# Edge tables of a graph transformer kernel: type codes written first, weight and count sums added in a second series

## The chip, the cores and the metric

The kernel is one launch on one core of one Trainium2 chip. The metric is the device time of that launch in microseconds (us). Engines are named as in the profile: PE (matmul), PEld (its weight load), DVE (vector), ACT (scalar), POOL (GpSimd), SP (issues most DMAs).

## The reference, cut to what matters

384 nodes with 1024 features pass four pairs of a graph layer and a feed-forward layer, each on a layer norm of x and each added to x. The edge list has 12,672 entries (99 tiles of 128), each with a source, a destination, a type and a weight. Three things are computed from it, for each cell (source, destination) of a 384 x 384 matrix:

- for the attention of the first graph layer, the type of the *last* edge of that cell chooses a weight that is added to the scores; cells with no edge are masked;
- for the second and third graph layers, the *number* of edges in the cell;
- for the fourth graph layer, the *sum of the edge weights* in the cell.

```
mask = full(-inf).at[src, dst].set(softplus(type_weights)[edge_type - 1])     # layer 1: last edge wins
attn = softmax(q2 @ k2.T * scale + mask);  x += (attn @ v2) @ wo.T + bo
...                                                                           # fp6-quantised ffn
deg = segment_sum(1, dst); msg = norm * alpha * x[src]; segment_sum(msg, dst) # layers 2, 3: counts
...
w_out = segment_sum(edge_weight, src); w_in = segment_sum(edge_weight, dst)   # layer 4: weight sums
```

## The kernel before, in words

**Projections.** Six square 1024 x 1024 weights come first: wq, wk, wiq, wv, wik, wiv; then attention; then wo. Each weight is four 1 MB pieces in four `raw` slots and eight *units* of 1024 columns. For each unit ACT rounds the raw values to fp32r (`w_hi`, L340), DVE subtracts to get the rest (`w_lo`, L345), and PE does three matmuls (L350 to L352). There are four `w_hi`/`w_lo` buffers, so unit u can be split only when PE is done with unit u-4 (`unit_used`). In code, `hi_upto(u)` and `lo_upto(u)` issue all splits up to unit u. DVE also does the feed-forward weight's quantisation, 176 steps in a fixed order (L386 to L406, the same eleven steps again and again): after each split it does `pace` of them; what is left is done ahead of wo's second evacuation (L1298).

**Edges.** During wq, wk and wiq, PE and DVE compare the keys of each tile's 128 edges (`compare_group`, L1133; groups of three tiles), and for batches of groups (`BATCHES`, issued at the units `BATCH_UNIT`) DVE works out per edge: its cell (duplicates within a tile but the last go to a spare cell), the summed weight, the count and the type code (`edge_batch`, L1146 to L1153). POOL then scatters each tile with one indirect DMA that *adds* 12 bytes per edge (weight, count, code) into one of three DRAM tables `edge_tab`, round robin (L671). Within a table each DMA waits until the one before has landed. A code is a float whose exponent grows by enough from tile to tile of a table that the largest code survives the sum. The three tables are zeroed first (L520, 1.7 MB each).

**Reading them back.** SP waits for all 99 scatters and for the split of all wiv units, since seven of the nine table tiles (128 x 384 x 3) lie in the `raw` slots (L553). `mask_rows(nt)` on DVE (L1214 to L1221) takes the largest code of the three tables and selects the mask row tile; `chunk_scores(0)` needs `mask_rows(0)`. DVE does ten quantisation steps ahead of it.

**Attention** runs in 24 chunks (8 head pairs x 3 row tiles), PE, DVE and ACT handing each other tiles: scores (L1891), mask and maximum (L1231), exp (L801), shares (L1240, L1241), transposes (L1902), and once per three chunks the values (L1926) and their split (L795, L1255). In the first four chunks PE also *merges* the tables: `merge(i)`, six times three identity matmuls that sum weights or counts of the three tables in PSUM (L1913), which ACT copies to `w_out` and `counts` (L809). All four wo pieces are loaded when the merges are done, and wo's first four units are split at chunk 13 (ACT, L340) and 15 (DVE, L345). `w_out` is stored to DRAM and read back for the fourth graph layer.

**After attention**: wo, layer norm 1, quantisation of its output, the ffn matmuls (L1971), then layer norm 2. Its square root on ACT (L735) is `layer_std(2)`; then come the transposes of `counts` on PE (L1980), degrees on DVE (L1334, L1335), w1 and the second graph layer. Each engine runs its instructions in program order, so an ACT wait placed ahead of `layer_std(2)` holds layer norm 2.

## Time and profile before

| | us |
|---|---|
| median of 3 runs (lowest, highest) | 2109.74 (2106.18, 2113.78) |
| the profiled execution: its time, its span | 2110.2, 2108.4 |
| PE busy, share of the span | 1863.9, 88% |
| DVE busy | 1436.9, 68% |
| ACT busy | 1027.3, 49% |
| POOL busy | 207.6, 10% |

The mean granted clock of TensorE is 0.939 of full speed. In the profile, busy time is counted by engine; times count from the first instruction, and what one engine waited for is given in brackets behind an arrow. The chain of waits is the chain of work that ended last, followed back: a piece that stands in it had to end for the span to end when it did. The time of the execution is 1.8 us above its span. The profile after the first 600 us is a mixture of experts, two more graph layers and a grouped feed-forward layer, in which PE is the busy engine and nothing of the edge tables is near the chain.

### The profile page before, as it was taken

What the parts mean: (1) busy time and instruction counts of PE and PEld (TensorE: products, weight loads), DVE (VectorE), ACT (ScalarE), POOL (GpSimd) and SP (SyncE); (2) the same over time, 40 slices, a digit from 0 to 9 for tenths busy, and PEclk for the clock granted to TensorE, in tenths of its full rate; (3) what the DMA queues carried; (4) which work ended last, traced back from release to release, by engine and by line L of the source; (5) the groups of instructions that cost most, each with busy time, mean ns of one, the idle gap of its engine ahead of it and who ended that gap; (6) DMA issues with size and microseconds to landing.
All of it is one profiled execution on the core that took longest, in us unless ns stands there. A gap on an engine that the chain in (4) does not pass through costs nothing.

```text
span 2108.4 us, 24823 instructions
## 1 busy us (share of the span) xinstructions
PE 1863.9 (88%) x8429; PEld 1341.6 (64%) x8429; DVE 1436.9 (68%) x2214; ACT 1027.3 (49%) x1582; POOL 207.6 (10%) x138
## 2 busy tenths in 40 slices
PE   7999758778859999999999999987697769999998
PEld 6999523545547777777777777766496635555553
DVE  6878547794357989898889888984543775344252
ACT  3233226322116888888878878872242213334241
POOL 1788800000000000000000000000000000000000
PEclk9999879989779999999999999998799878999999
DMA  9644233202017999999999999983032116999997
GB/s 371 150 107 115 1 112 120 80 0 78 19 40 278 353 368 346 372 352 369 354 341 364 358 352 341 368 329 130 21 120 91 81 60 231 402 378 402 363 372 293
DMA packets 104622, 494.55 MB, mean 235 GB/s; under 512 B 26760, under 2 KB 29704, under 8 KB 60256
## 3 DMA queue, kind: packets, MB, share of 16 engines
q1 hardware_dynamic: 85600, 481.64, 59.8%
q0 software_dynamic: 17504, 11.66, 3.9%
q8 instruction: 47, 0.77, 0.2%
q10 hardware_dynamic: 1440, 0.23, 0.1%
q14 instruction: 31, 0.25, 0.0%
HBM read 477.73 MB, written 15.75 MB: 234 GB/s over the span
## 4 chain that ended last, share of the span: by engine, by line
PE 57%; DMA 16%; DVE 14%; issue 6%; ACT 4%; POOL 3%; ACTq 0%; SPq 0%; POOLq 0%; DVEq 0%
PE bank L350 12%; PE bank L351 12%; PE bank L352 12%; PE bank L2208 7%; DMA raw<-in_c_fc 6%; DMA edge_tab<-vals,cell 4%; DVE w_lo L345 3%; POOL edge_tab L671 3%; DMA raw<-in_w_up 3%; PE bank L1971 2%; ACT w_hi L340 2%; PE bank L2016 2%; DMA raw<-in_c_proj 1%; DVE w_lo L487 1%; PE bank L1758 1%
## 5 line engine op out<-in xcount | busy, mean ns | idle before, releaser
L345 DVE TENSOR_TENSOR w_lo<-raw,w_hi 128x1024 fp32r<-128x1024 f32 x616 | 724.7, 1222 | 188.4 <-ACT w_hi L340 175.6
L340 ACT ACTIVATE w_hi<-raw 128x1024 fp32r<-128x1024 f32 x612 | 626.0, 1054 | 387.4 <-PE bank L352 336.7
L350 PE MATMUL bank<-w_hi,hid_hi 128*120 128x512 f32 x512 | 211.2, 413 | 7.9 <-DVE w_lo L345 7.0
L350 PE MATMUL bank<-w_hi,xe_hi 128*120 128x512 f32 x512 | 205.3, 401 | 7.9 <-DVE w_lo L345 5.2
L351 PE MATMUL bank<-w_lo,xe_hi 128*120 128x512 f32 x512 | 202.3, 395 | 0.0
L352 PE MATMUL bank<-w_hi,xe_lo 128*120 128x512 f32 x512 | 202.2, 395 | 0.0
L351 PE MATMUL bank<-w_lo,hid_hi 128*120 128x512 f32 x512 | 201.9, 394 | 0.0
L352 PE MATMUL bank<-w_hi,hid_lo 128*120 128x512 f32 x512 | 201.9, 394 | 0.0
L487 DVE TENSOR_TENSOR w_lo<-raw,w_hi 128x1024 fp32r<-128x1024 f32 (+1 forms) x92 | 98.7, 1098 | 129.1 <-ACT w_hi L482 129.1
L671 POOL DMA_INDIRECT edge_tab<-vals,cell x99 | 170.4, 1721 | 86.7 <-DVE vals L1153 43.2
L2208 PE MATMUL bank<-raw,act_sb 128*64 128x512 f32 (+1 forms) x704 | 162.6, 615 | 12.0 <-DVE x_res L1538 10.6
L482 ACT ACTIVATE w_hi<-raw 128x1024 fp32r<-128x1024 f32 (+1 forms) x96 | 90.3, 963 | 165.6 <-DMA raw<-in_w_up 99.4
L350 PE MATMUL bank<-w_hi,pair_hi 128*128 128x512 f32 x312 | 126.6, 406 | 20.8 <-DVE pair_lo L1651 11.3
L350 PE MATMUL bank<-pair_hi,w_hi 128*128 128x384 f32 x384 | 132.0, 344 | 8.8 <-DVE pair_lo L1079 6.5
L351 PE MATMUL bank<-pair_lo,w_hi 128*128 128x384 f32 x384 | 130.4, 340 | 0.0
L352 PE MATMUL bank<-pair_hi,w_lo 128*128 128x384 f32 x384 | 130.4, 339 | 0.0
L351 PE MATMUL bank<-w_lo,pair_hi 128*128 128x512 f32 x312 | 125.4, 402 | 0.0
L352 PE MATMUL bank<-w_hi,pair_lo 128*128 128x512 f32 x312 | 125.3, 402 | 0.0
L350 PEld LDWEIGHTS bank<-w_hi,hid_hi 128*120 128x120 f32 x512 | 92.8, 181 | 49.1 <-DVE w_lo L345 27.3
L2208 PEld LDWEIGHTS bank<-raw,act_sb 128*64 128x64 f32 (+1 forms) x704 | 49.7, 141 | 111.5 <-issue 99.4
L350 PEld LDWEIGHTS bank<-w_hi,xe_hi 128*120 128x120 f32 x512 | 93.3, 182 | 39.5 <-DVE w_lo L345 11.5
L352 PEld LDWEIGHTS bank<-w_hi,xe_lo 128*120 128x120 f32 x512 | 93.3, 182 | 26.0
(366 smaller groups left out, 2817.2 us busy)
## 6 DMA issues: line engine op xcount, KB each, us to landing
raw<-in_c_fc SPq DMA_DIRECT2D x128, 1024.0 KB, 6.2
raw<-in_c_proj SPq DMA_DIRECT2D x128, 1024.0 KB, 7.0
raw<-in_w_down SPq DMA_DIRECT2D x80, 1024.0 KB, 9.2
raw<-in_w_up SPq DMA_DIRECT2D x40, 1024.0 KB, 10.4
raw<-in_w SPq DMA_DIRECT2D x10, 1024.0 KB, 5.2
edge_tab<-zero_tab SPq DMA_DIRECT2D x3, 1729.5 KB, 22.8
tab<-edge_tab SPq DMA_DIRECT2D x9, 576.0 KB, 8.3
raw<-in_wq SPq DMA_DIRECT2D x4, 1024.0 KB, 12.0
```

The source lines that it names most:

```text
L340: act.activation(w_hi[u % SPL][:], raw[n % RAW][:, u % 2, :], ACT.Copy).then_inc(hi_done, 1)
L345: dve.tensor_tensor(w_lo[u % SPL][:, 0:w], raw[(u // 2) % RAW][:, u % 2, 0:w], w_hi[u % SPL][:, 0:w].bitcast(F32), ALU.subtract).then_inc( ...
L350: pe.matmul(o, lh, rh, start=start, stop=False)
L351: pe.matmul(o, lh, rl, start=False, stop=False)
L352: return pe.matmul(o, ll, rh, start=False, stop=stop)
L482: act.activation(w_hi[u % SPL][:, 0:w], self.raw(g, v), ACT.Copy).then_inc(hi_done, 1)
L487: dve.tensor_tensor(w_lo[u % SPL][:, 0:w], self.raw(g, v), w_hi[u % SPL][:, 0:w].bitcast(F32), ALU.subtract).then_inc(lo_done, 1)
L671: pool.indirect_dma_start(edge_tab[r], bass.IndirectOffsetOnAxis(ap=cell[:, t:t + 1].bitcast(U32), axis=0), vals[:, t, :], None, bounds_ch ...
L1758: ins = pe.transpose(bank[kt][:, nt * P:(nt + 1) * P], src[:, nt, kt * P:(kt + 1) * P], ident[:])
L1971: ins = pe.matmul(bank[4 + 2 * (i % 2) + h][:], xdT[:, kt, nt * P:(nt + 1) * P], wf[:, kt, h * HALF:(h + 1) * HALF], start=(kt == 0), stop ...
L2016: ins = pe.matmul(bank[3 * (r % 2) + dt][:], g_m[r % 2][:, st, dt * P:(dt + 1) * P], gnn[:, st, :], start=(st == 0), stop=(st == NT - 1))
L2208: ins = pe.matmul(bank[4 + h][m, :], act_sb[j % 2][0:r, t * P + k * (P // 2):t * P + (k + 1) * (P // 2)], raw3[n % SLOTS3][0:r, k, h * HAL ...
```

## The change

- `edge_tab` (three values per cell) becomes two sets of three tables: `code_tab` (one value, 0.6 MB each) and `sum_of` (two values, 1.15 MB each). Zeroing is the same number of bytes: `code_tab` first, then two pieces of wk, then `sum_of` and the small tables, the other wk pieces, and only then the 4 MB `wf`.
- POOL scatters 99 tiles of codes by plain indirect writes (no add), then 99 tiles of weights and counts by adding indirect DMAs; then two DMAs add the tables `sum_of[1]` and `sum_of[2]` to `sum_of[0]`, DRAM to DRAM, one after the other.
- Batches are (0,2), (2,6), (6,14), (14,24), (24,33) at units 2, 4, 8, 13, 18; the first two stand ahead of the other work of their unit. Quantisation at pace 2 starts at unit 7 instead of 4.
- Codes are read to tiles of their own (`ctab`), so SP no longer waits for the split of wiv; wo is loaded before them.
- The merges and the store of `w_out` are gone. `sum_of[0]` is read after attention into `w_cnt`; ACT copies the counts out of it ahead of `layer_std(2)`. It is read again, strided, for the fourth graph layer.
- wo's first four units are split during wiv: three by DVE ahead of wiv's second evacuation (with four quantisation steps behind each), the fourth after it (none). ACT splits all four ahead of its table load for exp.

```diff
-EXP0 = 12
+EXP0 = 4
 TABS = 3
 PER = ET // TABS
-BATCHES = ((0, 4), (4, 12), (12, 22), (22, PER))
-BATCH_UNIT = (3, 7, 12, 18)
-MERGES = {0: (0,), 1: (1, 2), 2: (3, 4), 3: (5,)}
+BATCHES = ((0, 2), (2, 6), (6, 14), (14, 24), (24, PER))
+BATCH_UNIT = (2, 4, 8, 13, 18)
+QUANT_UNIT = 7
...
-            sp.dma_start(edge_tab[r].rearrange("(p n) o -> p (n o)", p=P).rearrange("p (k n) -> p k n", k=3),
-                         zero_tab[:].unsqueeze(1).broadcast_to([P, 3, TABLE // P])).then_inc(sem("edge_zero"), 16)
+            sp.dma_start(code_tab[r].rearrange("(p n) o -> p (n o)", p=P), zero_tab[:]).then_inc(sem("edge_zero"), 16)
         for i in range(2):
             load(PIECE["wk"] + i, a["wk"][i])
-        sp.dma_start(wf[:], a["wf"].rearrange("(t p) c -> p t c", p=P)).then_inc(wf_in, 16)
+        for r in range(TABS):
+            sp.dma_start(sum_of[r].rearrange("(p n) o -> p (n o)", p=P).rearrange("p (k n) -> p k n", k=2),
+                         zero_tab[:].unsqueeze(1).broadcast_to([P, 2, TABLE // P])).then_inc(sem("tab_zero"), 16)
         for tab in (row_tab, sum_tab):
             sp.dma_start(tab[N:N + P, :], zero_tab[:, 0:D]).then_inc(sem("tab_zero"), 16)
         for i in range(2, SQ):
             load(PIECE["wk"] + i, a["wk"][i])
+        sp.dma_start(wf[:], a["wf"].rearrange("(t p) c -> p t c", p=P)).then_inc(wf_in, 16)
...
-        sp.wait_ge(lo_done, unit_of("wiv") + 8)
+        square("wo", a["wo"])
         sp.wait_ge(unit_used, unit_of("wv") + 8)
         for r in range(TABS):
             sp.wait_ge(sem(f"edge_added{r}"), 16 * PER)
         for nt in range(NT):
             for r in range(TABS):
-                sp.dma_start(tabs[TABS * nt + r][:],
-                             edge_tab[r][nt * P * N:(nt + 1) * P * N, :].rearrange("(p n) o -> p n o", p=P)) \
+                sp.dma_start(ctab[r][:, nt, :],
+                             code_tab[r][nt * P * N:(nt + 1) * P * N, :].rearrange("(p n) o -> p (n o)", p=P)) \
                     .then_inc(sem(f"tab_in{nt}"), 16)
-        sp.wait_ge(sem("merged"), 2 * NT)
-        sp.wait_ge(sem("codes_merged"), NT)
-        square("wo", a["wo"])
-        for nt in range(NT):
-            sp.dma_start(w_tab[nt * P * N:(nt + 1) * P * N, :].rearrange("(p n) o -> p (n o)", p=P), w_out[nt][:]) \
-                .then_inc(sem("w_stored"), 16)
         for i in range(2):
             load(PIECE["w1"] + i, a["w1"][i])
         sp.wait_ge(sem("s_ready"), 2 * CHUNKS)
-        sp.wait_ge(sem("w_stored"), 16 * NT)
         sp.dma_start(x[:], a["x"].rearrange("(t p) c -> p t c", p=P)).then_inc(x_in, 16)
         sp.wait_ge(dve_evac, DVE_EVAC.after("wiv"))
         sp.dma_start(brow[0][:], a["bf"].partition_broadcast(P)).then_inc(sem("bf_in"), 16)
+        sp.wait_ge(sem("sums_added"), 32)
+        sp.wait_ge(pe_bank, PE_BANK.after("to"))
+        sp.dma_start(w_cnt[:], sum_of[0][0:CELLS, :].rearrange("(t p n) o -> p t n o", p=P, n=N)) \
+            .then_inc(sem("cnt_in"), 16)
...
-                    pool.indirect_dma_start(edge_tab[r],
+                    pool.indirect_dma_start(code_tab[r],
                                             bass.IndirectOffsetOnAxis(ap=cell[:, t:t + 1].bitcast(U32), axis=0),
-                                            vals[:, t, :], None, bounds_check=TABLE - 1, compute_op=ALU.add) \
+                                            code_val[:, t:t + 1], None, bounds_check=TABLE - 1) \
                         .then_inc(sem(f"edge_added{r}"), 16)
+        pool.wait_ge(sem("tab_zero"), 16 * (TABS + 2))
+        for i in range(PER):
+            for r in range(TABS):
+                t = table_tile(i, r)
+                pool.wait_ge(sem(f"edge_added{r}"), 16 * (PER + i))
+                pool.indirect_dma_start(sum_of[r],
+                                        bass.IndirectOffsetOnAxis(ap=cell[:, t:t + 1].bitcast(U32), axis=0),
+                                        vals[:, t, :], None, bounds_check=TABLE - 1, compute_op=ALU.add) \
+                    .then_inc(sem(f"edge_added{r}"), 16)
+        pool.wait_ge(sem("edge_added0"), 32 * PER)
+        for r in range(1, TABS):
+            pool.wait_ge(sem(f"edge_added{r}"), 32 * PER)
+            if r > 1:
+                pool.wait_ge(sem("sums_added"), 16 * (r - 1))
+            pool.dma_start(sum_of[0].rearrange("(p n) o -> p (n o)", p=P),
+                           sum_of[r].rearrange("(p n) o -> p (n o)", p=P), accum_op=ALU.add, max_dma_last_dim=8192) \
+                .then_inc(sem("sums_added"), 16)
...
-        hi_upto(unit_of("wiv") + 8)
+        hi_upto(unit_of("wo") + 4)
...
-            for i in MERGES.get(c, ()):
-                act.wait_ge(sem("merge_pe"), i + 1)
-                act.activation(counts[:, i // 2, :] if i % 2 else w_out[i // 2][:], bank[7][:, 0:N], ACT.Copy) \
-                    .then_inc(sem("merged"), 1)
-            if c == 13:
-                hi_upto(unit_of("wo") + 4)
...
+        act.wait_ge(sem("cnt_in"), 16)
+        for nt in range(NT):
+            act.activation(counts[:, nt, :], w_cnt[:, nt, :, 1], ACT.Copy).then_inc(sem("counts_in"), 1)
...
+            if u in BATCH_UNIT[:2]:
+                for s in (2 * u - 2, 2 * u - 1):
+                    compare_group(s)
+                edge_batch(BATCH_UNIT.index(u))
...
+        def before_wiv(h):
+
+            if h:
+                lo_upto(unit_of("wo") + 3)
+
+        n_stage("wiv", add_bias(v2, brow[0]), before=before_wiv, ahead=False)
+        pace[0] = 0
+        lo_upto(unit_of("wo") + 4)
+        pace[0] = 4
...
-            if c == 6:
-                dve.wait_ge(sem("merged"), 2 * NT)
...
-            if c == 15:
-                pace[0] = 0
-                lo_upto(unit_of("wo") + 4)
-                pace[0] = 4
...
+        dve.wait_ge(sem("counts_in"), NT)
...
-        def merge(i):
-
-            nt, f = i // 2, i % 2
-            pe.wait_ge(sem(f"tab_in{nt}"), 16 * TABS)
-            if i:
-                pe.wait_ge(sem("merged"), i)
-            for r in range(TABS):
-                ins = pe.matmul(bank[7][:, 0:N], ident[:], tabs[TABS * nt + r][:, :, f], start=(r == 0),
-                                stop=(r == TABS - 1))
-            ins.then_inc(sem("merge_pe"), 1)
...
+        pe.wait_ge(sem("counts_in"), NT)
```

## Rows read from the trace of the kernel before

**Rows 1.** The chain of waits at the end of the scatters: start us, us, what.

```profile
263.64 6.41 DMA tab<-edge_tab
270.15 0.68 DVE code L1214
```

**Rows 2.** POOL's indirect DMAs: page row (busy, mean, idle); us, times waited; min/median/max ns.

```profile
L671 POOL DMA_INDIRECT edge_tab<-vals,cell x99 | 170.4, 1721 | 86.7 <-DVE vals L1153 43.2
...
  DMA edge_tab<-vals,cell: 17.3, 12
...
L679 POOL DMA_INDIRECT x_rows<-row_tab,slot_tok x9: 1072/1507/2041, 620.6 to 1332.7; - x9
...
L697 POOL DMA_INDIRECT sum_tab<-y_sb,slot_tok x8: 1713/1765/1852, 739.4 to 1417.1; - x8
```

**Rows 3.** POOL in order of time: start, us, what, [idle before <- releaser].

```profile
47.34 1.77 POOL L671 DMA_INDIRECT edge_tab<-vals,cell  x1 [43.18 <-DVE vals L1153]
...
57.47 1.56 POOL L671 DMA_INDIRECT edge_tab<-vals,cell  x1 [4.63 <-DMA edge_tab<-vals,cell]
...
63.86 1.54 POOL L671 DMA_INDIRECT edge_tab<-vals,cell  x1 [0.30 <-issue]
...
124.84 2.38 POOL L671 DMA_INDIRECT edge_tab<-vals,cell  x1 [0.30 <-issue]
```

**Rows 4.** DVE in order of time, units 2 and 3 of wq.

```profile
36.77 1.22 DVE L345 TENSOR_TENSOR w_lo<-raw,w_hi 128x1024 fp32r<-128x1024 f32 x1
...
45.20 0.17 DVE L1146 SCALAR_TENSOR_TENSOR vals<-dead,ti 128x12 f32<-128x12 f32 x1
```

**Rows 5.** ACT in order of time around the end of wiv, and at layer norm 2.

```profile
229.16 1.06 ACT L340 ACTIVATE w_hi<-raw 128x1024 fp32r<-128x1024 f32 x1 [3.13 <-PE bank L352]
230.24 1.28 ACT L728 ACT_TABLE_LOAD   x1
...
245.88 1.62 ACT L776 ACTIVATE sel_a<-ones,type_sp 128x384 f32<-128x384 f32 x3 [14.15 <-issue]
...
496.04 0.20 ACT L735 ACTIVATE std<-vpe 128x3 f32<-128x3 f32 x1 [16.75 <-DVE vpe L1062]
```

**Rows 6.** DVE in order of time, from wiv's second evacuation to its last step before the mask.

```profile
245.84 1.89 DVE L1197 TENSOR_TENSOR v<-bank,bias_row 128x512 f32<-128x512 f32 x3 [10.12 <-PE bank L352]
...
249.87 0.69 DVE L404 TENSOR_TENSOR wq_t<-wq_t,wq_t 128x512 f32<-128x512 f32 x1
...
254.64 0.69 DVE L400 SCALAR_TENSOR_TENSOR wf<-wq_t,wf 128x512 f32<-128x512 f32 x1
```

**Rows 7.** The merges' matmuls (busy us, mean ns), then DVE's scores of chunks 2 and 6.

```profile
L1913 PE MATMUL bank<-tab,ident 128*128 128x384 f32 x36 | 20.1, 703 | 1.3 <-ACT counts L809 1.3
...
286.37 0.55 DVE L1231 CUSTOM_DVE_ANT_0 att_s<-bank,att_mask 128x384 f32<-128x384 f32 x1
...
315.01 0.55 DVE L1231 CUSTOM_DVE_ANT_0 att_s<-bank,att_mask 128x384 f32<-128x384 f32 x1
```

**Rows 8.** The chain of waits: the values of head pairs 1, 2, 4 and 5.

```profile
324.32 2.09 PE bank L1926 x12
...
332.94 2.08 PE bank L1926 x12
...
355.80 3.17 PE bank L1926 x12
...
365.52 2.09 PE bank L1926 x12
```

**Rows 9.** DVE in order of time: one quantisation step beside POOL's scatters, one without.

```profile
219.37 0.79 DVE L396 TENSOR_SCALAR wq_t<-wq_t 128x512 f32<-128x512 f32 x1
...
418.07 0.43 DVE L396 TENSOR_SCALAR wq_t<-wq_t 128x512 f32<-128x512 f32 x1
```

**Rows 10.** DMA issues: what, queue, KB each, median us from issue to landing.

```profile
row_tab<-xn POOLq DMA_DIRECT2D x1, 1536.0 KB, 5.7
...
sum_tab<-y_sb,slot_tok POOLq DMA_INDIRECT x8, 10.0
```

More of the change, by code:

```diff
@@ L132, in new @@
         return place(name, region(int(np.prod(shape[1:])) * size), shape, dt)
-    RAW_AT = region(RAW * 8 * D)
-    raw = [place(f"raw{i}", RAW_AT + 8 * D * i, [P, 2, D], F32) for i in range(RAW)]
+    raw = [new(f"raw{i}", [P, 2, D], F32) for i in range(RAW)]
     w_hi = [new(f"w_hi{i}", [P, D], F32R) for i in range(SPL)]
@@ L216, in program @@
     code = place("code", XR + 9216, [P, N], F32)
-    vals = place("vals", XR + 10752, [P, ET, 3], F32)
-    w_out = [place(f"w_out{i}", KEYS + 1536 * i, [P, N], F32) for i in range(NT)]
+    code_val = place("code_val", XR + 10752, [P, ET], F32)
+    vals = new("vals", [P, ET, 2], F32)
     zero_tab = place("zero_tab", PB[2], [P, TABLE // P], F32)
@@ L223, in program @@
     bit_1 = place("bit_1", PB[1] + 1536 * 7, [P, N], I32)
-    tabs = [place(f"tab{j}", RAW_AT + 4608 * j if j < 7 else PB[0] + 4608 * (j - 7), [P, N, 3], F32)
-            for j in range(NT * TABS)]
+    ctab = [place(f"ctab{r}", at, [P, NT, N], F32) for r, at in enumerate((PB[0], PB[0] + 4608, KEYS))]
+    w_cnt = place("w_cnt", PA[2], [P, NT, N, 2], F32)
+    w_cnt3 = place("w_cnt3", WF + 9216, [P, NT, N, 2], F32)
     q2T = place("q2T", F0, [P, KT, N], F32)
@@ L241, in program @@
     proj_b = place("proj_b", WF + 16384, [EXPERTS, D], F32)
-    down_b = place("down_b", WF + 20480, [EXPERTS, D], F32)
+    down_b = place("down_b", WF + 28672, [EXPERTS, D], F32)
     gnn = place("gnn", PA[2], [P, NT, HALF], F32)
@@ L264, in program @@
     give_t = place("give_t", PB[0] + 8192, [P, N], F32)
-    ct = place("ct", WF + 24576, [P, NT, N], F32)
+    ct = place("ct", WF + 24064, [P, NT, N], F32)
     h2 = place("h2", PA[1], [P, NT, D], F32)
@@ L273, in program @@
     ksq = [place(f"ksq{i}", WF + 3072 + 1536 * i, [P, N], F32) for i in range(2)]
-    vtmp = [place(f"vtmp{i}", WF + 14336 + 2048 * i, [P, HALF], F32) for i in range(3)]
+    vtmp = [place(f"vtmp{i}", WF + 18432 + 2048 * i, [P, HALF], F32) for i in range(3)]
     wtmat = place("wtmat", WF, [P, NT, N], F32)
     wt_t = place("wt_t", WF + 4608, [P, NT, N], F32)
-    wt_u = place("wt_u", WF + 9216, [P, NT, N], F32)
+    wt_u = place("wt_u", WF + 18432, [P, NT, N], F32)
     ew_parts = new("ew_parts", [P, ET, 4], BF16)
@@ L290, in program @@
     sum_tab = nc.dram_tensor("sum_tab", [N + P, D], F32, kind="Internal").ap()
-    edge_tab = [nc.dram_tensor(f"edge_tab{r}", [TABLE, 3], F32, kind="Internal").ap() for r in range(TABS)]
-    w_tab = nc.dram_tensor("w_tab", [CELLS, 1], F32, kind="Internal").ap()
+    code_tab = [nc.dram_tensor(f"code_tab{r}", [TABLE, 1], F32, kind="Internal").ap() for r in range(TABS)]
+    sum_of = [nc.dram_tensor(f"sum_of{r}", [TABLE, 2], F32, kind="Internal").ap() for r in range(TABS)]
     raw3 = [raw[(PIECE["ffn3"] + i) % RAW] for i in range(RAW)] \
-        + [place(f"raw3_{i}", WF + o, [P, 2, D], F32) for i, o in enumerate((0, 8192, 24576))] \
+        + [place(f"raw3_{i}", WF + o, [P, 2, D], F32) for i, o in enumerate((0, 8192, 16384))] \
         + [place("raw3_3", PB[2], [P, 2, D], F32)]
@@ L1145, in edge_batch @@
             dve.wait_ge(sem("key_cmp"), end)
-            dve.scalar_tensor_tensor(out[:, :, 2], part(dead), 0.0, part(ti1).bitcast(F32), ALU.is_equal, ALU.mult)
+            dve.scalar_tensor_tensor(part(code_val), part(dead), 0.0, part(ti1).bitcast(F32), ALU.is_equal, ALU.mult)
             link(dve.tensor_scalar(part(alive), part(dead), 0.0, None, ALU.is_equal))
@@ L1162, in key_unit @@
             for s in (2 * u - 2, 2 * u - 1):
-                if 0 <= s < PER:
+                if 0 <= s < PER and u not in BATCH_UNIT[:2]:
                     compare_group(s)
-            if u in BATCH_UNIT:
+            if u in BATCH_UNIT[2:]:
                 edge_batch(BATCH_UNIT.index(u))
@@ L1200, in _ @@
         dve.wait_ge(in_small, 16 * SMALL_LOADS)
-        n_stage("wiv", add_bias(v2, brow[0]), ahead=False)
+        def before_wiv(h):
[5 more added lines that the diff above has]
+        pace[0] = 4
         link(dve.memset(att_mask[:], -BIG * SCORE_LIFT))
@@ L1210, in mask_rows @@
         def mask_rows(nt):
-            t0, t1, t2 = [tabs[TABS * nt + r][:, :, 2] for r in range(TABS)]
+            t0, t1, t2 = [ctab[r][:, nt, :] for r in range(TABS)]
             dve.wait_ge(sem(f"tab_in{nt}"), 16 * TABS)
@@ L1674, in _ @@
         dve.wait_ge(sem("wt_in_sbuf"), 16)
-        link(dve.tensor_reduce(col["wout"][:], wtmat[:], AX.X, ALU.add))
+        link(dve.tensor_reduce(col["wout"][:], w_cnt3[:, :, :, 0], AX.X, ALU.add))
         dve.wait_ge(pe_bank, PE_BANK.after("win"))
@@ L1936, in _ @@
             turn_shares(c)
-            for i in MERGES.get(c, ()):
-                merge(i)
             if c >= 4 and c % NT == 1:
@@ L2268, in _ @@
         for st in range(NT):
-            ins = pe.matmul(bank[3][:, 0:N], ones[:], wtmat[:, st, :], start=(st == 0), stop=(st == NT - 1))
+            ins = pe.matmul(bank[3][:, 0:N], ones[:], w_cnt3[:, st, :, 0], start=(st == 0), stop=(st == NT - 1))
         ins.then_inc(pe_bank, 1)
```

11 lines of the change are left out of this document (4 added, 7 removed).

## The prediction

> **What bounds the kernel now.** The counts by stage come first: from wiv's end to the first attention transposes PE stands still. DVE gets wiv's last result at 245.8 us [rows 6], yet the mask's first instruction starts at 270.15, directly behind the load of the tables, which itself waited for the last of 99 scatters [rows 1]. So POOL's series sets the start of attention. Its row shows why: 170.4 us of issuing, 17.3 us of waiting for an earlier DMA of the same table, 26.2 us between instructions [rows 2]. It began at 47.34, released by DVE's first batch [rows 3]. Then the chain of waits runs through merges (20.1 us of PE [rows 7]) and, in the middle of attention, through wo's splits, where one step of two head pairs takes 22.9 us [rows 8]. What has to be seen is that the new second series takes as long as the old one, and that its result, the counts, is needed at layer norm 2, whose square root stood at 496.04 [rows 5]. Two clocks have to be added up: the chain's and POOL's.
>
> **The codes' end.** The first batch now stands behind unit 2's comparisons, which ended where the split at 36.77 began [rows 4]; from a batch's start to POOL's first issue took 45.20 to 47.34, 2.1 us [rows 3, 4]. First issue: 39.0, or 8.3 earlier. While start-up loads run, one round of three tables took 10.1 us, 47.34 to 57.47 [rows 3]; the same bytes are moved now, so I count two such rounds: the seventh issue is at 58, where it was at 63.86. From there 31 rounds took 63.86 to 261.3, 6.4 us each. What does a plain write cost POOL? The trace has none of 4 bytes. Its nearest rows are gathers without an add, 120 rows in 1.07 us at the least, against scatters that add, 1.71 for 120 rows at the least [rows 2] and 1.54 for these 128 [rows 3]. Bounds: 1.07 and 1.54. I take 1.1, since the add is what tells the rows apart, so a round of POOL's is about 4.8 with gaps and disturbance. But a landing under load took 4 to 7 us, so I take 5.3 a round: 58 + 31 x 5.3 = 222 us for the last issue. With the other bound it is 58 + 31 x 6.4 = 255.
>
> **The mask's start.** Codes are loaded behind wo's last piece, by about 240 if they end at 222, so DVE is late next. One wiv unit takes 4.17 us (four from the split at 229.16 to 245.84 [rows 5, 6]). wo's third unit can be split by ACT at 241.7, by DVE from 242.9 for 1.2; four quantisation steps at 0.55 follow (ten of them ran from 249.87 to 255.33 [rows 6]), to 246.3. The evacuation, 1.9, ends at 248.2, 0.5 late; the fourth split and the mask's clearing end at 250.6. ACT meanwhile has one more split (1.06), the table load (1.28) and 0.2, which were hidden before, and then the 3.2 of the selections [rows 5]: 251.7. DVE then needs 0.7 and the ten steps, 5.5: the mask starts at 258.0 instead of 270.15. **Gain 12.1** (with the late codes 255.4 + 1.5 landing + 5 load = 262, gain 8). Reading codes without a stride I count at nothing.
>
> **Attention.** Without merges, chunk 2's scores at 286.37 and chunk 6's at 315.01 [rows 7] lie four chunks apart at the steady 8.62 per three (324.32 to 332.94 [rows 8]): 11.5 instead of 28.6. **Gain 17.1.** The next two steps of pairs took 22.86 instead of 17.24, and the one after 9.72 instead of 8.62 [rows 8]; both excesses hold wo's splits, now paid in wiv. **Gain 6.7.** POOL is now active beside attention: a quantisation step that took 0.43 alone took 0.79 once beside it [rows 9]. If DVE's 48 share instructions all paid 0.36, it would be 17 us; most steps beside POOL paid little, so I take **2 lost**; a gain is excluded.
>
> **Quantisation.** Pace 2 starts three units later, 6 steps fewer; three wo units in wiv carry 12 more. So 6 fewer are left at the end of wo, where DVE alone is in the chain: 6 x 0.55, **gain 3.3**. The early units' DVE work moves by less than a unit and PE waits for none of it; the later 4 MB load is asked for only at unit 7. The sum on the chain is 12.1 + 17.1 + 6.7 + 3.3 - 2 = **37.2 us**.
>
> **The counts.** 99 adding scatters start at 222. One costs (170.4 + 26.2) / 99 = 1.99 us without table waits [rows 2]; bounds 1.85 undisturbed and 2.68 with the 2.38 of the disturbed issue [rows 3], so 183 to 265. I take 2.05, nearest to the mean: 203, to 425, landed 426.5. Then two adds of 1.15 MB from DRAM to DRAM, which the trace does not have. A plain store of 1536 KB from POOL took 5.7; the adding scatter of 480 KB took 10.0 under full load [rows 10], which by size would be 24. Bounds 4.3 and 24; I take 9, twice the plain bytes: 444.5. SP's issue and 1.15 MB load, 0.5 + 5.7, and three copies on ACT, 1.5: 452.2. SP is held until the adds are done; behind that wait are two expert pieces and small loads needed far later, at layer norm 2 or beyond. The square root is due at 496.0 - 37.2 = 458.8: hidden, by 6.6 us. This is the weakest place of the forecast: every microsecond beyond goes straight onto the chain, as layer norm 2 is queued behind ACT's wait. The size moved is the same as before in the fourth graph layer but for a doubled load, ready long ahead.
>
> The Trainium skill, "DMA: Bandwidth & Descriptors", section "Anatomy of one DMA — SWDGE (gpsimd) path", gives a DMA 2.0 us and its bytes at 436 GB/s: by that an add would be 4.7 us as an estimate, and the slack 15 instead of 6.6; it says nothing of the add's second read.
>
> **The rivals.** (1) *Plain writes cost POOL as much as adds.* For it: the work is the same 128 indices; against it: the gathers. Codes end at 255.4, counts at 255.4 + 203 + 27.2 = 485.6, ahead of 496.0 by 10.4: 2100 us. Chance 0.24. (2) *Slower than before: DVE starves POOL.* The issue at 124.84 took 2.38 beside DVE [rows 3]; attention and the quantisation behind it keep DVE busy all through the second series. At 2.68 each, 265 us from 222: counts at 514, 18 late: 2128. It decides from 2.49 per scatter on, (496.0 - 452.2) / 99 above 2.05. The mean of a stretch with DVE as busy was 1.99, which speaks against it. Chance 0.07. (3) *The DRAM adds take 24 each*: counts at 482, 2096; chance 0.10. (4) *DVE pays the 17 in attention*: 37.2 + 2 - 17 = 22 gained, 2088; chance 0.07. (5) *The first series does not get shorter at all*, as landings set it: last code at 261, counts at 491, 2105; chance 0.04. The forecast has 0.48.
>
> For rival 2 the Trainium skill, "SBUF — State Buffer", section "Who interferes with whom", has a rule: a DVE instruction in a two-port mode and a GpSimd instruction lock each other out fully, whoever starts second waits. By this the share instructions would hold scatters back; the 2.38 row agrees, the mean of all rows says that few are hit.
>
> **The numbers.** The profiled execution took 2110.2, 0.5 above the median of the runs; 2110.2 - 37.2 = 2073.0, the likeliest case. Its own range is 2063 (attention without idle early chunks, nothing lost to POOL) to 2080 (a few us of late counts). Stretched over rivals 1, 3 and 4 and values between the two prices of a plain write it is 2063 to 2103, leaving out rivals 2 and 5 and some tails. About 0.3%, 6.3 us, can be told from no change: faster 0.87, within 0.06 (rival 5 and the worst of 1), slower 0.07 (rival 2).
>
> **What would show it.** POOL's rows of the first series: about 1.1 us each and an end near 222. The mask's first instruction near 258, with a quantisation step right ahead of it, not a DMA. The values of head pairs 8.6 apart from the first on. The second series' scatters near 1.75 busy, an end near 425, two adds near 9. The wait of `layer_std(2)` still for DVE's variance; if it is for the count copies or their DMA, the forecast fails at POOL's clock, and the rows say whether by the writes, the scatters or the adds.

## The result, and the profile after

| | before | after |
|---|---|---|
| median (lowest, highest), first comparison | 2111.76 (2106.18, 2117.55), 4 runs | 2079.53 (2074.09, 2089.4), 4 runs |
| second comparison | 2112.85 (2104.19, 2117.95), 11 runs | 2077.17 (2066.47, 2086.24), 6 runs |
| the profiled execution, its span | 2110.2, 2108.4 | 2074.09, 2072.4 |

The ratio is 0.9852, 95% interval 0.9805 to 0.99, and 0.9841 (0.981 to 0.9872) in the second comparison: some 32 to 36 us shorter by the medians, 31 to 34 by the ratios. The interval is that of the ratio. In what follows "the root" is the square root of layer norm 2 on ACT (`layer_std(2)`), and a transfer's "landing" is the end of it.

**POOL.** The page's rows of its two series and of the additions (busy, mean ns | idle before), then two lines from the list of DMA issues (KB, median us):

```profile
L679 POOL DMA_INDIRECT sum_of<-vals,cell x99 | 167.5, 1692 | 36.8 <-issue 29.3 <-DMA sum_of<-vals,cell 7.6
L670 POOL DMA_INDIRECT code_tab<-code_val,cell x99 | 109.9, 1110 | 106.0 <-DMA code_tab<-code_val,cell 51.2 <-DVE vals L1166 32.6 <-issue 22.2
...
L688 POOL DMA_DIRECT2D sum_of<-sum_of x2 | 2.5, 1246 | 8.5 <-DMA sum_of<-sum_of 8.5
```

```profile
sum_of<-sum_of POOLq DMA_DIRECT2D x2, 1153.0 KB, 9.3
w_cnt<-sum_of SPq DMA_DIRECT2D x2, 1152.0 KB, 5.4
```

A scatter that adds still costs POOL what it did, 1.69 us against 1.72 [rows 2]; a plain one costs 1.11. The first series waited 51.2 us for landings, three times what it did before [rows 2]: POOL is no longer what sets its pace. In order of time on POOL (start, us, what, idle before), the first code, an early sum, the last sum and the two additions:

```profile
36.74 1.24 POOL L670 DMA_INDIRECT code_tab<-code_val,cell  x1 [32.57 <-DVE vals L1166]
...
295.12 1.55 POOL L679 DMA_INDIRECT sum_of<-vals,cell  x1 [0.30 <-issue]
...
422.04 2.32 POOL L679 DMA_INDIRECT sum_of<-vals,cell  x1 [0.30 <-issue]
423.83 1.58 POOL L688 DMA_DIRECT2D sum_of<-sum_of  x1
433.95 0.91 POOL L688 DMA_DIRECT2D sum_of<-sum_of  x1 [8.55 <-DMA sum_of<-sum_of]
```

**The mask's start.** DVE in order of time, with the split of wo's fourth unit, the clearing of the mask, the last quantisation step and the mask:

```profile
250.13 1.89 DVE L1214 TENSOR_TENSOR v<-bank,bias_row 128x512 f32<-128x512 f32 x3
251.94 1.26 DVE L345 TENSOR_TENSOR w_lo<-raw,w_hi 128x1024 fp32r<-128x1024 f32 x1
253.39 1.02 DVE L1228 MEMSET att_mask<- 128x1152 f32 x1 [0.19 <-issue]
255.81 0.71 DVE L1231 COPY_PREDICATED att_mask<-ident,type_sp 128x128 f32<-128x128 int32 x3 [1.40 <-ACT sel_b L792]
...
261.83 0.25 DVE L390 RECIPROCAL q_rec<-wf_scale 128x16 f32<-128x16 f32 x1
262.12 0.56 DVE L1239 TENSOR_TENSOR code<-ctab,ctab 128x384 f32<-128x384 f32 x1
```

No DMA stands in front of the mask any more [rows 1]: DVE waits 1.40 us for ACT's selections and from there works through its ten quantisation steps to the mask.

**Attention:** DVE's scores of chunks 2 and 6, which answer to [rows 7]:

```profile
278.10 0.55 DVE L1256 CUSTOM_DVE_ANT_0 att_s<-bank,att_mask 128x384 f32<-128x384 f32 x1
...
287.54 0.55 DVE L1256 CUSTOM_DVE_ANT_0 att_s<-bank,att_mask 128x384 f32<-128x384 f32 x1
```

They are 9.4 us apart instead of 28.6, and from there the head pairs follow each other in 8.6 to 8.8 us.

**Layer norm 2:** ACT in order of time, the copies of the counts and the square root, which answers to the last of [rows 5]:

```profile
448.55 1.44 ACT L853 ACTIVATE counts<-w_cnt 128x384 f32<-128x384 f32 x3 [6.52 <-DMA w_cnt<-sum_of]
...
458.87 0.20 ACT L751 ACTIVATE std<-vpe 128x3 f32<-128x3 f32 x1 [8.80 <-DVE vpe L1075]
```

The root still waits for DVE's variance. The copies end at 449.99, 8.9 us ahead of it: that is the slack of the counts.

**Where the 36.0 us of the two spans come from**, by points that exist in both. Units are counted from wq's first, which is 0: the split of unit 47 is wiv's last, 52 is wo's fifth, 59 the last of w1's four, and 60 the first of the experts' weights, which ACT can split when PE is done with w1's first.

| stretch | before | after | change |
|---|---|---|---|
| start to ACT's split of unit 47 | 229.16 | 233.23 | +4.07 |
| to the mask's first instruction | 40.99 | 28.89 | -12.10 |
| to the split of unit 52 | 114.72 | 88.95 | -25.77 |
| to the split of unit 59 | 29.28 | 29.29 | 0 |
| to the root of layer norm 2 | 81.89 | 78.51 | -3.38 |
| to the split of unit 60 | 15.15 | 15.15 | 0 |
| to the end | 1597.21 | 1598.38 | +1.17 |

**The first two rows belong together.** In the kernel before, POOL's series sets the mask, so a chain that reached unit 47 some 4 us later would have been hidden there. Taken from the start, the mask came 8.0 us earlier (262.12 against 270.15). And where the mask stood before depends on the execution: experiment 5 runs the edge tables of the kernel before unchanged, and its last scatter ended at 255.1 instead of 261.3. DVE's first instruction of the mask, before and in experiment 5:

```profile
270.15 0.66 DVE L1214 TENSOR_TENSOR code<-tab,tab 128x384 f32<-128x384 f32 x1 [14.81 <-DMA tab<-edge_tab]
```

```profile
264.45 0.66 DVE L1213 TENSOR_TENSOR code<-tab,tab 128x384 f32<-128x384 f32 x1 [3.70 <-DMA tab<-edge_tab]
```

There it started 29.87 us behind unit 47, only 1.0 more than in the changed kernel. Two executions do not tell which is the usual one, so the gain at the mask is 8.0 us in this pair of profiles and open beyond it.

**The stretch from the mask to unit 52 varies as well.** The same kernel executed again (experiment 11) took 91.50 us for it instead of 88.95: chunks 2 and 6 were 10.4 apart instead of 9.4, and from DVE's scores of chunk 23 to unit 52 it took 15.4 instead of 13.9, for the same 58 matmuls at a lower granted clock. In the windows (stretch, busy time and count of each engine, PEclk, DMA share, GB/s), the changed kernel and the same again:

```profile
337.14:351.07 13.93, 10.80 (x58) 6.66 (x57) 5.39 (x17) 4.33 (x12) 8.37 (x6) 1.00 0.56 153
```

```profile
338.28:353.69 15.41, 12.34 (x58) 7.26 (x57) 5.14 (x17) 4.32 (x13) 10.38 (x7) 0.89 0.51 138
```

**The first 4.07 us** belong to no step of the change. The windows of 60 to 130 us, before and after, have a granted clock of 1.00 and 0.93:

```profile
60.00:130.00 70.00, 65.05 (x509) 62.69 (x508) 55.37 (x199) 20.42 (x28) 54.03 (x33) 1.00 0.51 110
```

```profile
60.00:130.00 70.00, 65.06 (x482) 62.68 (x481) 52.66 (x194) 18.36 (x24) 42.72 (x40) 0.93 0.37 120
```

In the execution after, matmuls of 128x384 that start 0.18 us apart turn into ones 0.32 apart for about 3.2 us, at 41.1, 65.0, 88.8 and 112.8, each about 1 us after PE came back from the 1.6 us for which it waits for DVE's `pair_lo`. The clock is at the lower of its two levels there. On PE in order of time:

```profile
63.95 0.42 PE L350 MATMUL bank<-pair_hi,w_hi 128*128 128x384 f32 x1 [1.65 <-DVE pair_lo L1092]
64.21 0.34 PE L351 MATMUL bank<-pair_lo,w_hi 128*128 128x384 f32 x1
...
65.28 0.52 PE L350 MATMUL bank<-pair_hi,w_hi 128*128 128x384 f32 x1
65.60 0.52 PE L351 MATMUL bank<-pair_lo,w_hi 128*128 128x384 f32 x1
```

Before, the same waits are in the trace and the clock stays. Each stretch costs 1.55 us against before, 6.2 in all; a start-up that was 2.1 us quicker gives part of it back.

### The profile page after: what moved, and what is told of

Read it like the earlier page. It is cut to its first block, busy times and chain, and to the rows that moved or that the text cites. A ratio compares the mean times of both kernels' runs of the same rounds, so it can differ in the third digit from the quotient of the medians.

```text
span 2072.4 us, 24954 instructions
## 1 busy us (share of the span) xinstructions
PE 1852.8 (89%) x8393; PEld 1342.2 (65%) x8393; DVE 1439.0 (69%) x2221; ACT 1027.9 (50%) x1579; POOL 315.2 (15%) x239
## 4 chain that ended last, share of the span: by engine, by line
PE 71%; DVE 13%; DMA 9%; ACT 3%; issue 3%; ACTq 0%; SPq 0%; DVEq 0%; POOLq 0%
PE bank L350 17%; PE bank L352 16%; PE bank L351 16%; PE bank L2214 7%; DMA raw<-in_c_fc 4%; DMA raw<-in_w_up 3%; DVE w_lo L345 3%; PE bank L1976 2%; PE bank L2022 2%; ACT w_hi L340 1%; PE bank L1778 1%; PE bank L2141 1%; DVE w_lo L487 1%; PE bank L2259 1%; PE bank L1933 1%
## 5 line engine op out<-in xcount | busy, mean ns | idle before, releaser
L679 POOL DMA_INDIRECT sum_of<-vals,cell x99 | 167.5, 1692 | 36.8 <-issue 29.3
L670 POOL DMA_INDIRECT code_tab<-code_val,cell x99 | 109.9, 1110 | 106.0 <-DMA code_tab<-code_val,cell 51.2
```

The costliest lines, as they stand in the source:

```text
L670: pool.indirect_dma_start(code_tab[r], bass.IndirectOffsetOnAxis(ap=cell[:, t:t + 1].bitcast(U32), axis=0), code_val[:, t:t + 1], None, bo ...
L679: pool.indirect_dma_start(sum_of[r], bass.IndirectOffsetOnAxis(ap=cell[:, t:t + 1].bitcast(U32), axis=0), vals[:, t, :], None, bounds_chec ...
```

## The experiments

All are variants of the changed kernel but one. "Ratio" is the time over that of the kernel before, measured beside it, with its 95% interval. The two medians of the changed kernel lie 2.4 us apart, and those of the kernel before range from 2107.2 to 2112.9, so the verdicts rest on stages of the trace and the ratios bound the whole.

**1. Is it the add that costs POOL, or the bytes?**

```diff
-EXP0 = 4
+EXP0 = 12
...
-                                            code_val[:, t:t + 1], None, bounds_check=TABLE - 1) \
+                                            code_val[:, t:t + 1], None, bounds_check=TABLE - 1, compute_op=ALU.add) \
```

> The changed kernel with its 99 code scatters made adding ones again (4 bytes, first exponent 12 as before); all else as changed. Theory: the add is what costs POOL, not the 12 bytes. Then a scatter of the first series takes 1.5 to 1.75 us instead of 1.11, the last code goes out near 250 to 255 instead of 218.9, the mask starts at 262 to 264 (it starts at 262.1 now, bound by DVE), and the whole second series slides by 32 to 36 us: counts copied near 484, where the square root of layer norm 2 stood at 458.8, so the kernel gets 25 to 28 us longer (about 2100 to 2105). Rival (bytes are what costs): the first series stays at 1.1 us each, nothing moves, and the time stays at 2074 to 2080.

Measured: 2097.4 us, ratio 0.9938 (0.9909 to 0.9966). The page's row of the code series, and ACT at layer norm 2:

```profile
L670 POOL DMA_INDIRECT code_tab<-code_val,cell x99 | 167.0, 1687 | 87.8 <-DVE vals L1166 38.7 <-DMA code_tab<-code_val,cell 24.9 <-issue 24.2
```

```profile
482.08 1.41 ACT L853 ACTIVATE counts<-w_cnt 128x384 f32<-128x384 f32 x3 [36.44 <-DMA w_cnt<-sum_of]
483.61 0.20 ACT L751 ACTIVATE std<-vpe 128x3 f32<-128x3 f32 x1
```

Four bytes with an add cost what twelve did (1.69 us, against 1.72 in [rows 2]); without the add it is 1.11. The add is the price, and the rival is out. The mask still started 28.82 us behind unit 47's split and waited for no load: the last code scatter ended at 259.0, the loads went out from 260.59, the mask started at 265.80. That was just in time, in an execution whose chain passed unit 47 at 236.98; with the 229.16 of before the codes would have been last. The 21.1 us more from the split of unit 59 to that of unit 60 (114.73 against 93.66) are the counts' wait. Against the changed kernel that is 18 us by the medians and 23.6 by the spans, less than the 25 to 28 expected.

**2. How much slack do the counts have?**

```diff
+        for k in range(2, 4):
+            pool.wait_ge(sem("sums_added"), 16 * k)
+            pool.dma_start(sum_of[1]..., sum_of[2]..., accum_op=ALU.add, max_dma_last_dim=8192) \
+                .then_inc(sem("sums_added"), 16)
...
-        sp.wait_ge(sem("sums_added"), 32)
+        sp.wait_ge(sem("sums_added"), 64)
```

> The changed kernel with two more additions DRAM to DRAM (of the third table to the second, whose result nobody reads) ahead of the load of the counts. Theory: each costs 9 to 9.5 us, the counts come 18 to 19 later, at about 468 to 469, and the slack at layer norm 2, which the trace of the changed kernel gives as 458.8 - 449.9 = 8.9, is overrun: the kernel gets 9 to 10 us longer and the square root's wait is for the count copies. By the forecast's own slack of 6.6 it would be 12. Rival (the counts are not on the chain even then, since transposes and layer norm 2 leave more room): 0 to 3 us.

The third table is added to the second, and nobody reads that sum; the diff shortens the operands. Measured: 2089.8 us, ratio 0.9889 (0.9832 to 0.9946), 10 us above the changed kernel by the medians. ACT at layer norm 2:

```profile
469.52 1.41 ACT L858 ACTIVATE counts<-w_cnt 128x384 f32<-128x384 f32 x3 [29.42 <-DMA w_cnt<-sum_of]
471.05 0.20 ACT L756 ACTIVATE std<-vpe 128x3 f32<-128x3 f32 x1
```

The additions took 9.4 each, as said, and the mechanism holds; but the loss in the trace was 14.5 us (108.12 against 93.66 from unit 59 to unit 60), not 9 to 10. The slack is not the same in each execution: in this one PE's chain was 1.9 us ahead of that in the changed kernel's profile at unit 59 and the last sum 2.5 us later, so the slack was 8.9 - 4.4 = 4.5, and 2 x 9.4 - 4.5 = 14.3.

**3. wo's splits back in attention.**

```diff
-        hi_upto(unit_of("wo") + 4)
+        hi_upto(unit_of("wiv") + 8)
         table(ACT.Exp)
...
+            if c == 13:
+                hi_upto(unit_of("wo") + 4)
...
-        n_stage("wiv", add_bias(v2, brow[0]), before=before_wiv, ahead=False)
-        pace[0] = 0
-        lo_upto(unit_of("wo") + 4)
-        pace[0] = 4
+        n_stage("wiv", add_bias(v2, brow[0]), ahead=False)
...
+            if c == 15:
+                pace[0] = 0
+                lo_upto(unit_of("wo") + 4)
+                pace[0] = 4
```

> The changed kernel with the first four units of wo split at chunks 13 and 15 of attention again, as before. Theory: two stretches of attention take 22.9 and 9.7 instead of 17.2 and 8.6, 6.7 us more; DVE has one split less, 1.26, and less work ahead of wiv's second evacuation, so the mask starts 1 to 2 us earlier; 12 quantisation steps fewer are done by the end of wo's first half, up to 6.6 us. Together 6 to 12 us longer. Rival (what took the time in attention were the merges' aftermath and not the splits): no more than 2 us longer, values 8.6 apart all through.

Measured: 2085.64 us, ratio 0.9864 (0.9809 to 0.992). In the trace the mask started 26.91 behind unit 47 (2.0 earlier); two pairs in attention took 14.2 and 10.5 instead of 8.7 and 8.6, and the stretch to unit 52 took 96.60, 7.65 more; wo's second evacuation came 15.31 behind the split of unit 59 instead of 8.08. Together that is 12.9 us longer, just above the 6 to 12 expected; the medians show 6, and the profiled execution was the slowest of its four. So wo's splits cost 5.5 us in one pair and 1.9 in the next, 7.4 together; in the kernel before the three pairs of [rows 8] hold 6.7 of such excess. The rival is out.

**4. The ten steps ahead of the mask.**

```diff
-        pace[0] = 4
+        pace[0] = 5
...
-        quantise(10)
         mask_rows(0)
```

> The changed kernel without the ten quantisation steps ahead of the mask; five steps instead of four behind each later split take them over. Theory: these steps filled the wait for the tables, which is gone; DVE alone now sets the mask's start. The mask starts at 256.6 instead of 262.1, and of the ten steps at most two are left for the end of wo, 1.1 us: 4.4 to 5.5 us shorter than the changed kernel. Rival (the steps cost the same wherever they stand, or PE, ACT or the loads of the codes are as late): 0 to 1 us.

Measured: 2076.98 us, ratio 0.9835 (0.9782 to 0.9888). Half of the theory failed. The mask started 23.32 behind unit 47, 5.6 earlier, as said. But wo's second evacuation came 12.4 behind unit 59's split instead of 8.1: DVE has no free time in wo either, so the steps were moved from one stage that DVE bounds to another. POOL's series did not end earlier with the mask: ACT idled only 3.18 us ahead of the root.

**5. The kernel before without the merges.**

```diff
-                act.wait_ge(sem("merge_pe"), i + 1)
-                act.activation(counts[...] if i % 2 else w_out[...], bank[7][:, 0:N], ACT.Copy)
+                act.activation(counts[...] if i % 2 else w_out[...], ones[:, 0:1].broadcast_to([P, N]), ACT.Copy)
...
-            for i in MERGES.get(c, ()):
-                merge(i)
```

> The kernel before without the 18 identity matmuls that sum the tables; ACT writes ones to the same tiles instead (left out: the sums of weights and counts). All waits on these tiles stay. Theory: the merges' place in PE's order, in the chunks where each wait counts, is what the first head pairs paid; the scores of chunk 2 and of chunk 6 lie 11.5 apart instead of 28.6, 17 us gained, and the time is near 2093 to 2095. Rival (the loss is the start of the pipeline of attention and the masks of DVE, and merges only fill it): 28.6 shrinks by less than 6, and the time stays above 2104.

Measured: 2090.71 us, against 2107.2 for before beside it, ratio 0.9926 (0.9902 to 0.9949): 11 to 21 us, 16 by the medians, or about half of what the whole change brings. DVE's scores of chunks 2 and 6:

```profile
280.66 0.55 DVE L1230 CUSTOM_DVE_ANT_0 att_s<-bank,att_mask 128x384 f32<-128x384 f32 x1
...
290.77 0.55 DVE L1230 CUSTOM_DVE_ANT_0 att_s<-bank,att_mask 128x384 f32<-128x384 f32 x1
```

They lie 10.1 us apart, 18.5 less than in [rows 7]. The theory holds. This execution of a kernel that has nothing of the change also shows the low clock, in three stretches at 66.2, 89.9 and 114.0, and its last scatter ended at 255.1, where before had it at 261.3.

**6. No second series and no additions** (not shown in the diff: the loop of the additions is emptied too).

```diff
-        for i in range(PER):
+        for i in range(0):
...
-        sp.wait_ge(sem("sums_added"), 32)
+        sp.wait_ge(sem("tab_zero"), 16 * (TABS + 2))
```

> The changed kernel without the second series and the two additions (left out: the sums of weights and counts, which are read as zero); POOL is idle through attention and wo. Theory of the forecast: DVE pays 2 us to POOL in attention. From the mask's first instruction to the first split of wo's fifth unit took 88.95 us with POOL active; without it 87 to 88.5, and the whole kernel gets 0 to 3 us shorter. Rival 4 (the shared port costs up to 17 us, hidden so far by other gains): 72 to 84 us for that stretch, and the kernel gets 6 us shorter or more.

Measured: 2076.32 us, ratio 0.985 (0.9824 to 0.9875), the same as the changed kernel's within the scatter. The stretch from the mask to unit 52 took 87.95 us. With POOL's series the same attention took 88.64, 88.80 and 88.95 (experiments 2 and 1 and the changed kernel), but also 91.50 and 91.57 (experiments 11 and 10), at least partly by the clock. So beside the quickest of them POOL costs attention 0.7 to 1.0 us; what it costs beside the others isn't separated from the clock. Rival 4, with 15, is out.

**7. The batches of before.**

```diff
-BATCHES = ((0, 2), (2, 6), (6, 14), (14, 24), (24, PER))
-BATCH_UNIT = (2, 4, 8, 13, 18)
+BATCHES = ((0, 4), (4, 12), (12, 22), (22, PER))
+BATCH_UNIT = (3, 7, 12, 18)
```

> The changed kernel with the batches of before (four, at units 3, 7, 12 and 18, behind the other work of their unit); quantisation still from unit 7. Theory: DVE, not the codes, sets the mask's start, so an early first batch is worth nothing there. The first code goes out near 47 instead of 36.7, the last near 226 to 233 (landings set the early rounds, POOL catches up part), the mask starts at the same distance from the last split of wiv (28.9 us behind the split of unit 47) as in the changed kernel, and the counts come 2 to 9 us later, at 452 to 459: hidden or up to 3 us late. Time within 4 us of the changed kernel. Rival (forecast of the change: the early start is what lets the codes be ready): mask 5 to 8 us later and 8 us or more in the time.

Not shown in the diff: all four batches stand behind the other work of their unit. Measured: 2077.83 us, ratio 0.9845 (0.9819 to 0.9872), beside 2077.17 for the changed kernel (experiment 11). The first code went out at 47.91, the last ended at 233.2, the mask started 29.06 behind unit 47, and the counts were ready at 462.0, 3 us later than expected, with ACT idle for 3.34 us ahead of the root. That is 12.0 us later than in the changed kernel's profile and 9.1 later than in experiment 11. So the early start buys slack and no time. Experiments 1 and 7 each took one of the two means that make the codes early, and the mask stayed at its distance from unit 47; both at once were not tried.

**8 and 9. DVE's steps where it idles; the counts behind the root.**

```diff
-        pace[0] = 4
+        pace[0] = 5
         lo_upto(unit_of("wv"))
...
         lo_upto(unit_of("wiv"))
+        pace[0] = 4
...
-        pace[0] = 4
+        pace[0] = 3
...
-        quantise(10)
         mask_rows(0)
```

and, in the second of the two as well,

```diff
+        layer_std(2)
         act.wait_ge(sem("cnt_in"), 16)
         for nt in range(NT):
             act.activation(counts[:, nt, :], w_cnt[:, nt, :, 1], ACT.Copy).then_inc(sem("counts_in"), 1)
-        layer_std(2)
```

> The changed kernel without the ten quantisation steps ahead of the mask, with 17 of the 176 steps moved to the projections wv and wik (five per unit instead of four), where DVE waits 0.2 to 2.5 us a unit, and three instead of four per unit in wo. Theory: DVE sets both the mask's start and the end of wo, so both gain: the mask starts 5.5 us earlier, wo's second evacuation another 3 to 4.5, 8.5 to 10 us together. But the counts' deadline comes as much earlier while POOL keeps its pace: slack was 8.9 in the changed kernel's profile and 3.2 in that of the kernel with five steps per wo unit. So 0 to 6 us are lost to ACT's wait for the counts at layer norm 2. Net 3 to 9 us shorter than the changed kernel. Rival (quantisation earlier delays PE in wv and wik as much): units 24 to 47 take more than the 101.2 us they took, and nothing is gained.

> The kernel of the run with 17 steps moved early, and ACT's wait for the counts and its three copies put behind the square root of layer norm 2 instead of ahead of it; PE needs the counts 7.9 us after that root (458.87 to 466.81 in the changed kernel), less 1.5 for the copies. Theory: the deadline moves 6 us later, nothing of the gain is lost: 8.5 to 10 us shorter than the changed kernel (about 2064 to 2071 against 2074 to 2080), the root waits for DVE's variance only. Rival (ACT's part of the transposes behind the copies is late instead): the same time as with steps moved alone, or longer by 1.5 us.

Measured: 2071.23 us, ratio 0.9835 (0.981 to 0.9861), and 2062.86 us, ratio 0.9797 (0.9769 to 0.9825). Units 24 to 47 took 96.98 in both, as in every other kernel: the steps are free there, and the number in the expectation was wrong by a unit. The mask started 23.3 behind unit 47, 5.6 earlier. In wo only 0.6 was gained instead of 3 to 4.5 (7.48 behind unit 59 instead of 8.08): there DVE waits 1.17 us for ACT ahead of the last split (experiment 9), and two steps, a bias and statistics stand behind it. The first of the two paid for its gain at the root: ACT waited 21.08 us for the counts and took the root directly behind their copies, 83.8 behind the split of unit 59. In the second it was 78.3, and the root waited for DVE:

```profile
456.60 1.41 ACT L853 ACTIVATE counts<-w_cnt 128x384 f32<-128x384 f32 x3 [21.08 <-DMA w_cnt<-sum_of]
457.92 0.19 ACT L744 ACTIVATE table_out<-ones 128x1 f32<-128x1 f32 x1
458.13 0.20 ACT L751 ACTIVATE std<-vpe 128x3 f32<-128x3 f32 x1
```

```profile
455.43 0.20 ACT L751 ACTIVATE std<-vpe 128x3 f32<-128x3 f32 x1 [16.75 <-DVE vpe L1075]
456.12 1.48 ACT L854 ACTIVATE counts<-w_cnt 128x384 f32<-128x384 f32 x3 [0.48 <-DMA w_cnt<-sum_of]
```

**10. The counts behind the root alone.** The edit is the second diff of 8 and 9.

> The changed kernel with ACT's wait for the counts and the three copies behind the square root of layer norm 2, and nothing else. Theory: where the slack was 8.9 there is nothing to gain, and where an execution has it at 3 or less a little: 0 to 2 us shorter than the changed kernel, root waiting for DVE's variance. Rival (the copies stand in the way of the transposes' evacuation): 1 to 2 us longer.

Measured: 2077.88 us, ratio 0.9835 (0.9807 to 0.9863). From the root to the split of unit 60 15.08 us, against 15.15: neither gain nor loss, since nothing was late.

**11 and 12. The changed kernel and the kernel of 9 again, five rounds each.** No edit.

> The changed kernel as it is, a second time, beside the next three. Theory: the stretches of 2.6 to 2.9 us in which TensorE's granted clock was halved in the projections wq to wiq (four of them in the changed kernel's profile, none in that of before) belong to the execution and not to the change, since the kernel before without merges had three and one variant of the changed kernel none. Then this execution has between none and four of them, each worth 1.5 us, and the mask starts between 256 and 263. The time is 2074 to 2084. The series' ends lie within some 8 us of 424.4. Rival (they belong to the change): three or four again, and the first 24 units are never faster than in the changed kernel's profile.

> The kernel with 17 steps moved early and the counts behind the root, a second time, beside the changed kernel on the same chip. Theory: 10 to 15 us shorter than it (5.5 at the mask, 6 to 8 in wo, less what the clock takes back), about 2062 to 2067. Rival (the first comparison was the luck of one call): less than 5 us between the two.

Measured: 2077.17 us, ratio 0.9841 (0.981 to 0.9872), and 2072.55 us, ratio 0.982 (0.9797 to 0.9844). The changed kernel showed low-clock stretches again, at 64.1, 87.9 and 111.8. The kernel of 9, whose first 24 units are the same program, showed four of them the first time and, past the start-up, none the second; the run of 8 had none either. So they go with the execution, not with the change. What decides it was not found.

The second comparison of the best kernel gives 4.6 us, not 10 to 15: the rival (less than 5) came true in the time. The trace shows one loss: PE's chain, at unit 47, was 1.7 us ahead of that of run 9 and POOL 4.0 behind, and ACT waited 7.33 us for the counts behind the root.

```profile
453.56 0.20 ACT L751 ACTIVATE std<-vpe 128x3 f32<-128x3 f32 x1 [16.76 <-DVE vpe L1075]
461.10 1.41 ACT L854 ACTIVATE counts<-w_cnt 128x384 f32<-128x384 f32 x3 [7.33 <-DMA w_cnt<-sum_of]
462.41 3.14 ACT L760 ACTIVATE pair_hi<-bank 128x384 fp32r<-128x384 f32 x8
```

The evacuation of the transposes is queued behind the copies, so the split of unit 60 came 19.3 us after the root instead of 15.1: 4.2 lost. It beats the kernel before both times (intervals end at 0.9825 and 0.9844); that it beats the changed kernel is likely (by the ratios 11.6 and 4.4 us, the intervals overlap), not settled. The copies would have to stand behind that evacuation as well; this was not tried.

## Why the prediction held, step by step

The forecast was 37.2 us; the profiled executions differ by 36.1, the medians by 32.2 and 35.7. The mechanism was right at every step; that single terms agree to a tenth is in part luck, as the executions differ by more than that. By its steps:

- **The codes' end.** First issue 36.74 (said 39.0; 36.7 to 42.2 in the executions with this start); last code issued at 218.9 (said 222). A plain write costs 1.11 on the mean, said 1.1, between the bounds 1.07 and 1.54 of [rows 2, 3]; experiment 1 shows that it is the add. The rounds of the start-up took 7 us, not 10: the first issues of the three rounds were at 36.74, 43.89 and 50.74, so the seventh was 7 us ahead of the 58 said. From there to the end at 220.1 a round took 5.5, against the 5.3 said, so the two errors partly cancel. That landings and not POOL would set the pace is in the 51.2 us of waits.
- **The mask's start.** Gain 12.1 said. DVE, with ACT's selections ahead of it, is what the mask waits for, as the forecast had it, and its distance from unit 47's split was said exactly: 258.0 - 229.16 = 28.8, measured 28.89. At 262.12 instead of 258.0 it stands later by the 4.1 of the chain, which no step of the forecast contains. So the gain was 8.0 in this pair of profiles; the 12.10 of the table rests on a mark that did not set the mask before, and against the execution of experiment 5 (264.45) it would have been 2.3. Whether 270.15 is the usual place of the mask in the kernel before, no run here shows.
- **Attention.** 21.8 said (17.1 + 6.7 - 2), 25.8 measured, and 23.2 by the execution of experiment 11. Mis-sized: the merges' term, 19.2 in the trace (18.2 by experiment 11) and 18.5 in experiment 5, because chunks 2 and 6 follow each other in 9.4 to 10.6 us without merges, not in the 11.5 of the steady pace that I took; and the port, 0.7 to 1.0 in experiment 6 instead of 2. The two steps that hold the splits took 13.78 and 10.18 before (by DVE's scores) and 8.75 and 8.61 after, 6.6 against the 6.7 said; experiment 3, which puts the splits back, has 7.65 for the whole stretch.
- **Quantisation.** 3.3 said, 3.38 measured.
- **The sum** was met because +4.0 in attention and -4.1 on the way to unit 47 cancelled. Neither was foreseen, and both moved by some us from one execution to the next: this is luck.
- **The counts.** Scatters 203 us said, 204.0 measured (220.4 to 424.4); additions 9 each said, 9.1 and 9.5 measured. Between bounds of 4.3 and 24 that was a good guess rather than a derivation. Ready at 450.0, said 452.2; slack 8.9, said 6.6. The forecast called this its weakest place. The changed kernel shows 8.9 and 8.5 in two executions, experiment 2 had 4.5, the kernel with five steps in wo 3.2 and the one with late batches 3.4.
- **The rivals.** (1) has its time nearly right, 2100 said and 2097.4 measured in experiment 1, and its condition wrong. (2) needed 2.49 a scatter with the gap behind it; the series took 204.0 / 99 = 2.06 each. (3) and (4) are out by the 9.3 of an addition and by experiment 6. (5) has a germ of truth: landings did take over the pace of the first series, but the last code went out 42 us earlier than it said.
- **The pages.** By the Trainium skill, "DMA: Bandwidth & Descriptors", section "Anatomy of one DMA — SWDGE (gpsimd) path", an addition of 1.15 MB was estimated at 4.7 us; the trace has 9.3, and the measurement decides. By the Trainium skill, "SBUF — State Buffer", section "Who interferes with whom", the share instructions (L1266) and the scatters could hold each other back. The trace agrees for few of them: 8 of the 48 took longer than 0.42 us, the longest 0.72, 1.3 us in all, and in experiment 6, without the series, none did. The scatters took 1.69 on the mean and 1.55 at the least; how much of that is the port's, no run here shows.

## What to carry to other kernels

When a wait goes, look at what had been put there to fill it: the ten quantisation steps were free ahead of a late table and cost 5.6 us once it was early, and they only cease to cost where the engine truly idles. Work moved off the critical chain to an idle engine has a deadline on the chain: add up that engine's own time as well, take the slack as the least over several executions, and expect every later gain on the chain to shorten it. When two profiles are compared by stages, choose marks that set the next one in both kernels: unit 47 did so after the change and not before, and the 12.1 us counted from it were 8.0. And put the wait for such work behind everything that does not need it, on the engine that waits.

## What had not been expected of the hardware

- An indirect DMA of 128 rows of 4 bytes keeps POOL for 1.11 us on the mean as a plain write and for 1.69 as an adding one; 8 bytes with an add cost 1.69, 12 bytes 1.72. The add costs, the bytes do not.
- An accumulating transfer of 1153 KB from DRAM to DRAM took 8.6 to 10.1 us to land in six executions; the plain 1536 KB store of [rows 10] took 5.7.
- TensorE's clock fell to its lower level for about 3.2 us behind a wait of 1.6 us in some executions and not in others, with the same program up to there (experiments 9 and 12): the 16 units from 8 to 24 took 85.4 to 85.5 us where the clock held (the kernel before, and runs 8 and 12), 90.0 to 90.1 in nine executions, 88.5 and 92.6 in one each. From unit 60 to the end, where all kernels have the same instructions, executions took 1591 to 1602 us, and 1609 in experiment 6. Whole times of single executions can't tell 5 us here. Stages between two instructions can tell 1 us where the clock is the same, as units 24 to 47 do with 96.98 to 96.99 in all fourteen.
